# Two tables of second sums, counting moved to the second phase, idle products in the third

### What does this kernel compute?

```python
x_i, x_j = x[dst], x[src]
msg = relu(concat([x_i, x_j - x_i]) @ W_edge + b_edge)
agg = segment_max(msg, dst)               # 0 where a node has no edge
x = layernorm(x + agg + x @ W_res + b_res)

alph = sigmoid(alpha)
ax = segment_sum(w[:, None] * x[dst], src)
ax = alph * segment_sum(w[:, None] * ax[dst], src)
x = layernorm(x + clip(ax - x, -10, 10))
```

### What was edited?

The table `ax2` becomes two, one for groups 0 and 1 and one for groups 2 and 3, each with its own semaphore; both are cleared in the first phase. In the third phase only pairs of groups are compared (128 and 256 columns, twice, instead of 128 to 512) and merged (6 products instead of 10), and four idle products follow `back`. Those of the second phase write to other banks. The 0/1 tables of the count and its products move from the first phase into `spots` and `pack` of the second, where the products are summed over all batches in one bank, and the table of starts is made after the second phase. In the last phase both tables are read, and GpSimd adds them before it subtracts.

```diff
-        ax2, hd = table("ax2", NT, D), table("hd", NPAD, D)
+        ax2, hd = [table(f"ax2{t}", NT, D) for t in range(T)], table("hd", NPAD, D)
-        pHist = pQ[0:HI, 2 * (BLK + 1):2 * (BLK + 1) + LO + 1]
+        pHist = half(pX, 1)[0:HI, 0:LO + 1]
...
             for b in range(NB):
                 pool.wait_ge(phase["b"]["addi"], done(b))
                 pool.wait_ge(phase["b"]["sums"], done(b))
-                after(pool, b_sc, 64 * b)
                 for g in range(G if b < NB - 1 else G - 1):
-                    add("b", b, g, ax2, b_sc)
+                    if g % T == 0:
+                        after(pool, b_sc[g // T], 32 * b)
+                    add("b", b, g, ax2[g // T], b_sc[g // T])
...
             def difference(b, r, k):
-                pool.wait_ge(f_in[r], 32 * (k + 1))
+                pool.wait_ge(f_in[r], 48 * (k + 1))
+                nc.gpsimd.tensor_tensor(fa[:, r, :], fa[:, r, :], fb[:, r, :], ALU.add).then_inc(f_both, 1)
+                pool.wait_ge(f_both, done(b))
...
             def zeros(b, r, k):
-                act.dma_start(block_of(ax2, b), zero[:, 0:CH * D]).then_inc(tables_zeroed, 16)
+                for t in range(T):
+                    act.dma_start(block_of(ax2[t], b), zero[:, 0:CH * D]).then_inc(tables_zeroed, 16)
...
                 dve.wait_ge(p1_acc, done(b))
-                counts(b)
...
                 steps(b, r, k, 1)
-                places(b, r)
...
                     v.tensor_copy(hc[:, r, :, D], ids[:, ds(b * G, G)])
+                    for g in range(G):
+                        v.tensor_scalar(place_hi[:, q, g, :], upward[:, 0:HI], hi[:, ds(b * G + g, 1)], None, ALU.is_equal)
+                        v.tensor_scalar(place_lo[:, q, g, :], upward[:, 0:LO + 1], lo[:, ds(b * G + g, 1)], None, ALU.is_gt)
...
-                histogram(b, r)
...
                     for i in range(G):
-                        js = range(i, (i // T + 1) * T) if ph == "a" else range(i, G)
+                        js = range(i, (i // T + 1) * T)
...
                     hold(c_evac, done(b - 1))
+                    whole = isinstance(b, int)
+                    for g in range(G):
+                        nc.tensor.matmul(pHist, place_hi[:, q, g, :], place_lo[:, q, g, :], start=(whole and b == 0 and g == 0),
+                                         stop=(whole and b == NB - 1 and g == G - 1))
...
                             pack(*last_of(b, r, k))
-                            keep_busy(4)
+                            keep_busy(half(pX, 0), 4)
                     back(b, r, k)
-                    if ph == "a":
-                        keep_busy(4)
+                    keep_busy(half(pB, r % 2), 4 if ph == "a" else 4)
```

More of the change, by code:

```diff
@@ L196, in program @@
         again()
-        same_b = carve(P, 2, G, EB)
+        same_b = carve(P, 2, 6, P)
         hc = carve(P, RING, G, W)
@@ L209, in program @@
         hring = sb("hring", [P, RING, G * D])
-        carve, again = arena("late", 10300)
+        carve, again = arena("late", 11600)
         xn = carve(D + 1, RING, 2 * EB)
@@ L220, in program @@
         again()
-        fh, fa, fo = (carve(P, RING, CH * D) for _ in range(3))
+        fh, fa, fb, fo = (carve(P, RING, CH * D) for _ in range(4))
         fv, fpos, fneg = (carve(P, 2, CH * D) for _ in range(3))
@@ L239, in count_of @@
             return pQ[:, (g // 2) * EB + (g % 2) * (BLK + 1):(g // 2) * EB + (g % 2 + 1) * (BLK + 1)]
-        pHist = pQ[0:HI, 2 * (BLK + 1):2 * (BLK + 1) + LO + 1]
-        pTot, pIncl, pPack, pBefore = half(pD, 1)[:, 0:ET], half(pQ, 1)[:, 0:ET], half(pQ, 1)[:, 0:4 * W], half(pD, 1)[0:HI, ET:ET + 1]
+        pHist = half(pX, 1)[0:HI, 0:LO + 1]
+        pTot, pIncl, pPack, pBefore = half(pD, 1)[:, 0:ET], half(pQ, 1)[:, 0:ET], half(pQ, 1)[:, 0:4 * W], half(pX, 1)[0:HI, 2 * LO:2 * LO + 1]
         pOut = [t[:, 0:4 * W].rearrange("p (c w) -> p c w", w=W) for t in (half(pX, 1), half(pQ, 1))]
@@ L266, in program @@
             phase[ph] = s
-        a_sc, b_sc = sem_ring("a_sc", T), sem("b_sc")
-        h_where = sem("h_where")
+        a_sc, b_sc = sem_ring("a_sc", T), sem_ring("b_sc", T)
         c_in, c_spot, c_mm, c_evac, c_put, c_count, c_base, c_minus = (
             sem_ring("c_in"), *(sem(n) for n in ("c_spot", "c_mm", "c_evac", "c_put", "c_count", "c_base", "c_minus")))
-        u_made, u_moved = sem("u_made"), sem("u_moved")
+        u_below, u_made, u_moved = sem("u_below"), sem("u_made"), sem("u_moved")
         e_in, e_win, e_out = (sem_ring(n) for n in ("e_in", "e_win", "e_out"))
@@ L276, in program @@
         f_in, f_out = sem_ring("f_in"), sem_ring("f_out")
+        f_both = sem("f_both")
         f_diff, f_sum, f_stats, f_var, f_sd, f_recip, f_scale, f_done, f_clip, f_first = (
@@ L393, in feed_a @@
                     put(*last_of(b, r, k, RING + 1)[0:2])
[L394 to L399, removed]
             over(sp, NB, feed_a, peel=2)
@@ L406, in _ @@
             sp.dma_start(packed[ds(last_row + 2 * P, P), :], zero[:, 0:W]).then_inc(c_put, 16)
+            sp.wait_ge(u_made, 1)
+            sp.dma_start(starts_row.rearrange("o (h l) -> (o h) l", h=HI), start_of[:, :]).then_inc(u_moved, 16)
+            sp.wait_ge(u_moved, 16)
+            sp.dma_start(starts[:, :], starts_row).then_inc(u_moved, 16)
             def load_axe(b, r):
@@ L475, in load @@
                         load_h(n, n)
-                    sp.wait_ge(b_sc, 64 * NB - 16)
+                    for t in range(T):
+                        sp.wait_ge(b_sc[t], 32 * NB - 16 * t)
                 elif not (isinstance(b, int) and b < RING):
@@ L480, in load @@
                     load_h(b, r)
-                sp.dma_start(fa[:, r, :], block_of(ax2, b)).then_inc(f_in[r], 16)
+                sp.dma_start(fa[:, r, :], block_of(ax2[0], b)).then_inc(f_in[r], 16)
+                sp.dma_start(fb[:, r, :], block_of(ax2[1], b)).then_inc(f_in[r], 16)
             over(sp, NB, load)
@@ L520, in add @@
                                              compute_op=ALU.add).then_inc(into, 16)
-            pool.wait_ge(tables_zeroed, 16 * (NB + T * (NB // RING) + T + T + 1))
+            pool.wait_ge(tables_zeroed, 16 * (T * NB + T * (NB // RING) + T + T + T))
             for b in range(NB):
@@ L632, in _ @@
                               zero[:, 0:T * D].rearrange("p (j d) -> p j d", d=D)).then_inc(tables_zeroed, 16)
-            act.dma_start(ax2[NPAD:NT, :].rearrange("(p c) d -> p c d", p=P),
-                          zero[:, 0:G * D].rearrange("p (c d) -> p c d", c=G)).then_inc(tables_zeroed, 16)
+                act.dma_start(ax2[t][NPAD:NT, :].rearrange("(p c) d -> p c d", p=P),
+                              zero[:, 0:G * D].rearrange("p (c d) -> p c d", c=G)).then_inc(tables_zeroed, 16)
             where = [act.alloc_register(f"act_row{n}") for n in range(HALF)]
@@ L644, in sums_out @@
                     if not (isinstance(b, int) and b < 2):
-                        if ph == "a":
[L646 to L649, removed]
+                        for t in range(T):
+                            act.wait_ge((a_sc if ph == "a" else b_sc)[t], 32 * (b - 1))
                     nc.scalar.activation(sums[:, q, :, :].rearrange("p g d -> p (g d)"), half(pD, q)[:, 0:G * D],
@@ L875, in norm @@
                                 count[:, q, :].rearrange("p (h g) -> p h g", h=2), base, ALU.add).then_inc(p1_found, 1)
[L877 to L887, removed]
             def variance_of(b, r):
@@ L939, in _ @@
             dve.wait_ge(p1_found, NB)
-            v.tensor_scalar(minus[:, :], edges_in[:, LO:LO + 1], -1.0, None, ALU.mult).then_inc(c_minus, 1)
             ch.mark(v.tensor_scalar(dn[:, :], scol[:, :], 7, CH - 1, ALU.logical_shift_right, ALU.bitwise_and))
@@ L957, in _ @@
             dve.wait_ge(c_count, 1)
-            ch.mark(v.tensor_copy(before_hi[:, :], pBefore))
             whole, upper = by_two(pTot), by_two(pIncl)
@@ L966, in _ @@
             ch.link(v.tensor_tensor(slot[:, :], isfirst[:, :], pIncl, ALU.mult))
-            v.memset(origin[:, :], -1.0 * P).then_inc(u_made, 1)
-            dve.wait_ge(u_made, 1)
-            v.tensor_scalar(start_of[:, :], edges_in[:, 0:LO], before_hi[:, 0:1], None, ALU.add).then_inc(u_made, 1)
+            ch.link(v.memset(origin[:, :], -1.0 * P))
             ch.link(v.tensor_tensor_scan(origin[:, :], origin[:, :], zero[:, 0:NB * CH], 1.0 * P, ALU.add, ALU.add))
@@ L996, in compare @@
                         after(dve, s["sum"], done(b - 2))
-                    lo, hi = (g // T * T * P if ph == "a" else 0), (g + 1) * P
+                    same = same_a if ph == "a" else same_b
+                    lo_, hi_ = g // T * T * P, (g + 1) * P
                     skipped = (G - 1 - g) * P
[L999 to L1002, removed]
+                    slots = same[:, q, g // T * 3 + g % T:(g // T + 1) * 3 if g % T else g // T * 3 + 1, :]
+                    into = slots.rearrange("p c u -> p (c u)")
```

(25 more changed lines are left out.)

### What does the profiler show before the change?

One profiled execution on the slowest core, in us unless ns is written; L12 is line 12 of the kernel. 1 busy time (PEld: TensorE's weight loads), 2 busy tenths in 40 slices (PEclk: granted clock), 3 DMA queues, 4 the chain that ended last, 5 costly groups with the idle time before them and its releaser, 6 DMA issues.

```text
span 3289.9 us, 66420 instructions
## 1 busy us (share of the span) xinstructions
PE 2718.5 (83%) x14900; PEld 2157.8 (66%) x14900; DVE 2167.1 (66%) x8892; ACT 861.1 (26%) x2460; POOL 2092.1 (64%) x1674
## 2 busy tenths in 40 slices
PE   6787777777787699899998688888888888886998
PEld 5666666666566466666666487787777877884343
DVE  7777777777777765565655375555555555555998
ACT  3444444444444200000000000000000000002999
POOL 7776667666666088888888745555555555555443
PEclk8666666666666798999999887777777767766999
DMA  7666666666665377777777766666666666665997
GB/s 194 167 169 170 162 167 164 168 162 161 170 166 155 111 120 123 120 123 124 123 122 123 118 153 135 140 143 135 136 136 139 139 136 141 135 136 120 299 297 255
DMA packets 595192, 506.48 MB, mean 154 GB/s; under 512 B 373873, under 2 KB 425329, under 8 KB 595138
## 3 DMA queue, kind: packets, MB, share of 16 engines
q1 hardware_dynamic: 364946, 364.14, 40.3%
q0 software_dynamic: 137632, 51.35, 17.8%
q10 hardware_dynamic: 92560, 90.42, 9.0%
HBM read 324.96 MB, written 180.67 MB: 154 GB/s over the span
## 4 chain that ended last, share of the span: by engine, by line
DMA 21%; PE 20%; POOL 19%; DVE 15%; issue 13%; SPq 6%; ACT 5%; DVEq 1%; ACTq 0%; POOLq 0%
DMA ax<-sums,addi_b 14%; POOL ax L519 14%; PE pQ L1150 8%; POOL axe L519 5%; DMA packed<-early 5%; DVE early L852 3%; ACT early L590 3%; DMA axe<-sums,addi_a 2%; DVE late L826 2%; DVE place_lo L882 2%; PE pX L1301 1%; DVE place_hi L881 1%; PE pQ L1299 1%; PE pX L1302 1%; PE pX L1299 1%
## 5 line engine op out<-in xcount | busy, mean ns | idle before, releaser
L512 POOL DMA_INDIRECT early<-in_x,gidx x782 | 744.0, 951 | 319.5 <-issue 223.1
L519 POOL DMA_INDIRECT ax<-sums,addi_b x391 | 610.0, 1560 | 522.4 <-ACT sums L650 385.6
L519 POOL DMA_INDIRECT axe<-sums,addi_a x391 | 611.4, 1564 | 200.4 <-issue 188.0
L650 ACT ACTIVATE sums<-pD 128x256 f32<-128x256 f32 x196 | 75.1, 383 | 1526.0 <-DMA ax<-sums,addi_b 802.1
L1219 PE MATMUL pB<-ident,middle 128*64 128x128 f32 x1568 | 318.0, 388 | 27.3 <-DMA middle<-axe 27.3
L1032 DVE COPY_PREDICATED eb<-em,pX 128x256 f32<-128x256 int32 x98 | 43.2, 441 | 424.8 <-ACT em L685 424.8
L1139 PE MATMUL pD<-wnode,late 65*128 65x64 f32 x1568 | 300.9, 375 | 20.8 <-DMA late<-in_xt 20.8
L1139 PEld LDWEIGHTS pD<-wnode,late 65*128 65x128 f32 x1568 | 300.6, 294 | 23.9 <-issue 20.8
L1219 PEld LDWEIGHTS pB<-ident,middle 128*64 128x64 f32 x1568 | 289.1, 208 | 37.9 <-issue 27.5
L1241 PE MATMUL pD<-vals,early 128*128 128x64 f32 x1960 | 264.7, 295 | 26.2 <-DVE vals L989 26.2
L1241 PEld LDWEIGHTS pD<-vals,early 128*128 128x128 f32 x1960 | 251.7, 209 | 49.7 <-issue 49.7
(11 more groups left out here) (172 smaller groups left out, 5448.0 us busy)
## 6 DMA issues: line engine op xcount, KB each, us to landing
srow<-in_src_row SPq DMA_DIRECT2D x294, 256.0 KB
late<-in_xt SPq DMA_DIRECT2D x98, 256.0 KB
hd<-late SPq DMA_DIRECT2D x98, 256.0 KB
ax<-zero ACTq DMA_DIRECT2D x98, 256.0 KB
keep<-nf_row SPq DMA_DIRECT2D x196, 128.0 KB
eb<-hd SPq DMA_DIRECT2D x98, 256.0 KB, 3.5
middle<-axe SPq DMA_DIRECT2D x196, 128.0 KB, 3.1
hd<-eb SPq DMA_DIRECT2D x98, 256.0 KB
```

Of the source, the lines that this page charges most:

```text
L512: nc.gpsimd.indirect_dma_start(rows[:, r, g % G, half_row:half_row + D], None, x, at(gidx[:, b * 2 * G + g:b * 2 * G + g + 1])).then_inc(p ...
L519: nc.gpsimd.indirect_dma_start(table_, at(addi[ph][:, col:col + 1]), sums[:, b % 2, g, :], None, compute_op=ALU.add).then_inc(into, 16)
```

### What were the times without the change?

| what | before |
|---|---|
| time, median of 3 runs | 3301.59 us (3299.24 to 3305.38) |
| profiled execution: time, span | 3291.73 us, 3289.9 us |
| TensorE, VectorE, ScalarE, GpSimd busy | 2718.5, 2167.1, 861.1, 2092.1 us |
| granted TensorE clock, mean | 0.772 |
| first phase, to about 1150 us | about 10.9 us per batch |
| one 0/1 table of the count (place_hi, place_lo) on VectorE | 255 and 259 ns, 8 per batch |
| second phase, to about 1885 us | about 7.5 us per batch |
| third phase, to about 3020 us | about 11.4 us per batch |
| last phase, to the end | about 2.67 us per batch |
| the last phase's subtraction, 128x512 on GpSimd | 1265 ns, one per batch |

### Did it help?

Run time went down by 10.0%.

The changed kernel took 2968.56 us, the median of eight runs (2961.91 to 2982.62), against 3301.79 us for the kernel before: a ratio of 0.8996, 95% interval 0.8974 to 0.9017. That is 333 us less.

A forecast was written before the change was run, and what follows sets the result against it. Each phase has its own limit: gathers in the first, GpSimd in the second, GpSimd and DMA in the third, DMA in the last. 3302 - 295 - 80 + 20 + 60 = 3007 us, 8 times in 10 between 2890 and 3110.

The forecast's parts named there:

- adds into one table land while those into the other are issued: Third phase: two tables hide some 4 us of landing and hand-over, 11.4 us a batch becoming 8.4, a gain of 295 us.
- the floors of GpSimd (7.45 us) and DMA (7.4 us): Third phase: four adds take GpSimd 7.45 us and DMA is busy 7.4 us a batch, so 8.4 us was taken.
- The idle products: Third phase: idle products should lift TensorE's clock from 0.71 towards the 0.94 of the second phase.
- a clock that stayed low: Third phase: TensorE at its lower clock would need about 12.8 us a batch, giving 3437 us; slower had chance 0.06.
- The first phase: First phase: without the count, gathers are the next limit, 9.9 instead of 10.9 us a batch; 80 us gained.
- the step that failed: Second phase: it takes over the count while GpSimd sets its pace; 20 us added, with the table of starts made at its end.
- the fourth block's bytes: Last phase: a third more bytes make 2.67 us a batch at least 3.2, GpSimd's two operations fit; 60 us added.

### Why was the prediction right, and where it was not?

**The main cause: adds into one table land while those into the other are issued.** The prediction had a batch of the third phase bound by four adds of 1.86 us and some 4 us of landing and hand-over, and expected two tables to hide the latter. They do, and this is the main cause of the 333 us by which the kernel became faster: the third phase fell from 1105.1 to 773.8 us. When only the order was put back, with everything else of the change left in, it took 1148.3 us and the kernel 3325.0 us (one run) instead of about 2953 (the 3282.8 us that the kernel before took beside it, times the ratio 0.8996). The prediction took 8.4 us per batch, because the floors of GpSimd (7.45 us) and DMA (7.4 us) lay so close; the measured 773.8 / 98 = 7.9 us is nearer to both. DMA was busy 0.94 of it, which is 7.4 us again. The term was 295 us and measured 331. No run kept the wide merge with two tables. Without idle products TensorE was busy 667 of 730 us, 7.1 us of a batch of 7.8, and the wide merge of 20 passes had taken 0.9 to 1.7 us longer than that of 12 (2.44 and 4.53 us against 1.52 and 2.82). By this estimate TensorE would have needed 8 to 9 us with the wide merge, so part of the gain may need the narrow one too.

**The idle products.** The prediction counted on them to lift TensorE's clock in the third phase, and made a clock that stayed low its way to a slower kernel. They were not needed, and the clock did not stay low. With the change but without them, the clock was 0.83 instead of 0.89 (0.71 in the kernel before) and the kernel took 2947.0 us, a ratio to the kernel before of 0.8972 (0.8950 to 0.8994), whose interval overlaps that of the whole change; with them alone the kernel before stayed as it was (0.9995, 0.9979 to 1.0011). With them in place and only the order of the adds put back, the clock was 0.74: the overlap of the adds raised it more than the idle products did.

**The first phase.** The step was that without the count the gathers, 9.9 us per batch, become the limit, worth 80 us. The gathers' waits for TensorE fell from 95 to 0.9 us, a batch of gathers took 10.1 us, and the phase fell by 100 us. The last gather ended 76.5 us earlier, which is about the 80; the other 24 us lie between the last gather and the first add of the second phase (77.4 us before, 53.8 after), and the prediction had no term for that stretch. With the count left in the first phase, and all else changed, the first phase took 1144.7 us again, with 80.5 us in that stretch, and the kernel 3058.1 us, against the same 2953: the move is worth about 105 us as a whole.

**The second phase: the step that failed.** The prediction gave the count there 20 us; the phase grew by 40.7. But 25 to 28 us of such growth appear with no count in it: with the count left in the first phase it took 785.1 us, and in the kernel before with a second table that is only cleared 789.7, against 760.1 and 761.4 in two kernels without that table (the kernel before, and the same with idle products in the third phase). With the cleared table GpSimd's waits for landings in that phase rose from 3.0 to 20.5 us. In the kernels with the count in the second phase it took 786.6 to 800.8 us (one profile each), so the count itself costs 2 to 16 us over 785.1. The prediction had no term for a cost of the second table outside the last phase. That cost reached 80 us in the kernel before (ratio 1.0227): 28 us in the second phase and 51 in the third, where a batch's last add landed about 0.5 us later. In the changed kernel's third phase GpSimd waited 38 us in all for landings, so most of such a delay may be covered there by the other table's adds; no run separates it. Why a table that nobody touches any more makes adds land later was not settled: the traces show when it happens, not whether it is the place of the tables in memory or the stores that cleared it.

**The last phase.** The prediction added 60 us for the fourth block's bytes, at 3.2 us or more per batch, and let GpSimd's two operations fit. The total, 74.8 us, was near by luck, as the reason was another. With both blocks loaded and only GpSimd's addition left out, a batch took 2.86 us, at 367 GB/s, so the bytes do not need 3.2 us; the phase took 298.4 us instead of about 355, so 56 us are GpSimd's second operation. GpSimd had room for it (215.47 of 280 us busy), but VectorE had not: it was busy 274.40 of 280 us, and three of its operations there went from 420 to 650 ns, from 421 to 488 and from 167 to 648 ns beside the additional GpSimd work. Together that is 0.78 us more per batch, and a batch grew from 2.66 to 3.41 us. The remaining 18 us over the kernel before are a lengthening of the same three operations (0.18 us per batch), and no run shows that the bytes themselves cost any of it. The smallest operation, on 128x8 values with two inputs in SBUF (the on-chip memory), shows how: it took 0.13 us each of the 21 times when it started outside a GpSimd operation, and 0.83 us on average the 61 times when it started within one, 57 of which ended together with it. The Trainium skill, page SBUF — State Buffer, section Who interferes with whom, says that VectorE shares its second port pair with GpSimd as an exclusive lock, that a VectorE instruction with two SBUF inputs contends for it with a GpSimd instruction that reads SBUF, as does one in a two-port mode, and that whichever issues first holds it for its whole instruction. The trace agrees for the operation on 128x8 values.

**The sum.** 3007 us was forecast and 2968.6 measured. The terms were -295, -80, +20 and +60 us; by the two profiled executions they are -331.3, -100.1, +40.7 and +74.8. The two gains were too small by 56 us together, the two costs by 35, and these errors partly cancel in the total.

### What carries over to other kernels?

Where accumulating DMAs into one table must wait for each other's landing, split the table before anything else: two tables let the issuing engine run at its own pace, and here putting the order back alone took away the whole gain of the phase. Idle products that lift TensorE's clock were worth nothing here, where the adds set the pace, so read first what ends the wait of the engine that is last. Before an elementwise operation is given to GpSimd because it has room, look at VectorE beside it: its operations may lengthen though nothing in the program makes them wait, here from 0.13 to 0.83 us on average where they started within one of GpSimd's.

### What was not expected of the hardware?

A table of 25.7 MB that was cleared in the first phase and never read made later adds into other tables land later: the second phase went from 761.4 to 789.7 us and the third from 1095.0 to 1146.2, while the first, which had the stores, kept its length. The cause is open. And 0.94 of DMA's time in use was compatible with batches within half a microsecond of GpSimd's pace (7.9 against 7.45 us).
